# A mixture-of-experts layer: first blocks loaded after ten batches, results read back and added batch by batch

**Profiler page.** One profiled execution on the slowest core, in us unless ns is written; L12 is line 12 of the kernel. 1 busy time (PEld: TensorE's weight loads), 2 busy tenths in 40 slices (PEclk: granted clock), 3 DMA queues, 4 the chain that ended last, 5 costly groups with the idle time before them and its releaser, 6 DMA issues.

```text
span 238.1 us, 4100 instructions
## 1 busy us (share of the span) xinstructions
PE 137.2 (58%) x942; PEld 117.2 (49%) x943; DVE 151.3 (64%) x720; ACT 104.0 (44%) x328; POOL 145.8 (61%) x170
## 2 busy tenths in 40 slices
PE   7298796688787831100899996777495691000000
PEld 6176675576575721000897895676394580000000
DVE  5448999989898898301489984564464540002995
ACT  3266758698757641300465563434243431002330
POOL 4000677777777777771077777777777777750560
PEclk9659889999999995555699999999979977555555
DMA  4998111111111113512444453433343211108994
GB/s 113 298 296 243 39 45 57 48 55 53 50 59 46 57 56 99 170 56 66 95 123 112 125 140 94 117 91 114 86 111 99 56 42 37 39 9 273 349 289 148
DMA packets 30568, 26.53 MB, mean 111 GB/s; under 512 B 4396, under 2 KB 26673, under 8 KB 30544
## 3 DMA queue, kind: packets, MB, share of 16 engines
q1 hardware_dynamic: 22992, 14.90, 23.3%
q0 software_dynamic: 4352, 8.47, 11.0%
q10 hardware_dynamic: 3200, 2.90, 3.9%
HBM read 15.63 MB, written 12.21 MB: 117 GB/s over the span
## 4 chain that ended last, share of the span: by engine, by line
POOL 28%; DVE 24%; PE 16%; issue 15%; ACT 8%; DMA 7%; SPq 1%; POOLq 0%; DVEq 0%; ACTq 0%
POOL expert_results L351 25%; DVE xa L255 7%; ACT xn L401 3%; POOL expert_rows L334 3%; DMA expert_results<-ye,dst 3%; PE bank L976 3%; PE bank L899 2%; DMA yg<-expert_results 2%; DVE xa L598 2%; PE bank L842 2%; DVE st L605 2%; PE bank L878 2%; DVE xa L569 1%; DVE qsb L580 1%; PE bank L869 1%
## 5 line engine op out<-in xcount | busy, mean ns | idle before, releaser
L351 POOL DMA_INDIRECT expert_results<-ye,dst x72 | 71.6, 995 | 32.3 <-issue 19.5
L334 POOL DMA_INDIRECT expert_rows<-xf,slots x64 | 64.0, 1000 | 41.1 <-DVE slots L659 22.2
L976 PE MATMUL bank<-xeT,ew 128*128 128x128 f32 x288 | 42.3, 294 | 1.9 <-issue 1.1
L976 PEld LDWEIGHTS bank<-xeT,ew 128*128 128x128 f32 x288 | 38.3, 207 | 4.1 <-issue 3.9
L759 DVE TENSOR_SCALAR dst<-xe,eblk 128x1 uint32<-128x1 f32 x72 | 18.0, 266 | 35.1 <-DMA expert_results<-ye,dst 21.1
L988 PE MATMUL bank<-ew,hT 128*128 128x128 f32 x144 | 24.2, 294 | 14.0 <-DVE hT L766 14.0
L255 DVE SCALAR_TENSOR_TENSOR xa<-yg,wts,xa 128x128 f32<-128x128 f32 x48 | 16.4, 418 | 22.0 <-DMA yg<-expert_results 22.0
L988 PEld LDWEIGHTS bank<-ew,hT 128*128 128x128 f32 x144 | 19.9, 200 | 16.8 <-DVE hT L766 14.1
L748 DVE COPY ew<-ew_sb 128x384 f32 x72 | 24.5, 381 | 2.9 <-issue 2.8
L963 PE MATMUL bank<-ident,xe 128*128 128x128 f32 x72 | 14.9, 290 | 16.8 <-DMA xe<-expert_rows 16.7
L506 ACT ACTIVATE ye<-bank 128x256 f32<-128x256 f32 x36 | 13.8, 384 | 23.0 <-PE bank L988 20.9
(11 more groups left out here) (134 smaller groups left out, 263.7 us busy)
## 6 DMA issues: line engine op xcount, KB each, us to landing
xe<-expert_rows SPq DMA_DIRECT2D x72, 65.0 KB, 1.9
yg<-expert_results SPq DMA_DIRECT2D x4, 512.0 KB, 9.0
yg<-expert_results ACTq DMA_DIRECT2D x4, 512.0 KB, 9.9
out_dram<-xa SPq DMA_DIRECT2D x8, 256.0 KB, 3.1
xs<-in_L_attn_x_dram SPq DMA_DIRECT2D x2, 768.0 KB, 9.9
expert_results<-ye,dst POOLq DMA_INDIRECT x72, 2.3
expert_rows<-xf,slots POOLq DMA_INDIRECT x64
expert_rows<-expert_rows SPq DMA_DIRECT2D x8, 65.0 KB
```

What stands on the lines that cost most here:

```text
L334: nc.gpsimd.indirect_dma_start(out=xbuf, out_offset=bass.IndirectOffsetOnAxis(ap=slots[:, col:col + 1], axis=0), in_=xf[:, t, :], in_offse ...
L351: nc.gpsimd.indirect_dma_start(out=y2, out_offset=bass.IndirectOffsetOnAxis(ap=dst[:, v:v + 1], axis=0), in_=ye[:, v, :], in_offset=None, ...
L976: ins = mm(banks[2 + p % 2][:, (2 * c + u) * P:(2 * c + u + 1) * P], ew[:, slot_of(i, 2 * p + u, WR), c * D:(c + 1) * D], xeT[:, p % 2, u ...
```

**Starting point.**

- median of 3 runs: 240.03 us (239.59 to 240.09)
- profiled execution: 239.95 us, span 238.1 us
- VectorE busy: 151.3 us (64%)
- GpSimd busy: 145.8 us (61%)
- TensorE busy: 137.2 us (58%)
- ScalarE busy: 104.0 us (44%)
- chain of waits, by engine: GpSimd 28%, VectorE 24%, TensorE 16%, issue 15%

**Reference program.**

```python
x = L0_attn_x                                            # (16, 256, 128)
x = x + _L0_attn_ref(_layernorm(x), W_qkv, W_out, b_out)  # linear attention
x = x + _L0_ffn_ref(_layernorm(x), router_w, gate_w, up_w, down_w)

# _L0_ffn_ref: T = 4096 tokens, E = 16, K = 2, capacity = 640
probs = softmax(xf @ router_w); w, idx = top_k(probs, K)
keep = rank of the token in its expert < capacity;  w = where(keep, w, 0)
gate, up = xe @ gate_w[e], xe @ up_w[e]                   # the rows of each expert
out = (silu(gate) * up) @ down_w[e] * w
combined[token] += out                                    # two terms for each token
```

**Change tried.** Blocks now come in the order: the first 128 rows of each expert (16 blocks, two turns), then the other full blocks, then the partly filled ones. The first 16 are loaded as soon as the rows of ten batches have landed, and use the experts' weights in place. An expert with fewer than 128 rows after ten batches gives an empty block here, and its first block comes later. The table of the other blocks is computed on VectorE between the products of turn 0. The empty ends of the lists are written from SBUF by SyncE during turns 2 to 5. Counts at the end of each batch give the number of blocks to wait for; TensorE, after its last product, counts the landed blocks, and SyncE reads each batch back when its number is reached. VectorE makes all the additions (GpSimd and ScalarE had a quarter of the tiles before), and ScalarE stores each batch.

The diff, cut to its core:

```diff
+    EARLY = 10
+    FIRSTS = E // U
+    NFULL = -(-(K * NTOK - E * (BLK - 1)) // BLK)
+    TAILTURN = FIRSTS + (NFULL - E) // U
...
         @block.sync
-            empty_tails(sp, 0)
-            sp.wait_ge(T["rows"], 1)
-            turns = turns_of(sp)
-            first_rows = table_of(sp, row_i, 0, SPARE)
-            sp.wait_ge(d_tails, 16 * E)
-            sp.wait_ge(d_sc, 16 * NT * K)
-            load_turn(0, first_rows)
-            for i in range(1, STATIC):
-                load_turn(i, table_of(sp, row_i, i, SPARE))
...
-            sp.wait_ge(y_all, 1)
-            for g in range(0, NT // G, 2):
-                sp.dma_start(yg[:, G * g:G * g + G, :, :], y2_t[:, G * g:G * g + G, :, :]).then_inc(d_yg[g], 16)
-            for g in range(NT // G):
-                sp.wait_ge(f_out, (G - 1) * (g + 1))
-                sp.wait_ge(p_out, g + 1)
-                sp.dma_start(out_t[:, G * g:G * g + G, :], xa[:, G * g:G * g + G, 0:D]).then_inc(d_out, 16)
+            sp.wait_ge(T["firsts"], 1)
+            sp.wait_ge(d_sc_early, 16 * EARLY * TB * K)
+            for i in range(FIRSTS):
+                load_turn(i, table_of(sp, firstrow_i, i, SPARE))
+            sp.wait_ge(T["tail"], 1)
+            sp.wait_ge(T["rows"], 1)
+            sp.wait_ge(d_sc, 16 * (NB - EARLY) * TB * K)
+            for i in range(FIRSTS, STATIC):
+                if i == TAILTURN:
+                    sp.wait_ge(d_tails, 16 * E)
+                load_turn(i, table_of(sp, row_i, later(i), SPARE))
+                if i < TAILTURN:
+                    empty_tails(i - FIRSTS)
...
+            sp.wait_ge(T["lasts"], 1)
+            for g in range(NB):
+                sp.wait_ge(b_landed, sp.value_load(last_i[0:1, g:g + 1], min_val=1, max_val=E + MAXN))
+                sp.dma_start(yg[:, tiles(g), :, :], y2_t[:, tiles(g), :, :]).then_inc(d_yg[g], 16)
...
         @block.gpsimd
-            pool.wait_ge(T["tables"], 1)
-            turns = turns_of(pool)
             for i in range(STATIC):
                 scatter_turn(i)
+            turns = turns_of(pool)
             with pool.Fori(STATIC, turns) as i:
                 scatter_turn(i)
-            (waits for all results, then the sums of every fourth tile)
...
         @block.scalar
+            for g in range(NB):
+                act.wait_ge(f_out, TB * (g + 1))
+                act.dma_start(out_t[:, tiles(g), :], xa[:, tiles(g), 0:D]).then_inc(d_out, 16)
...
         @block.vector
+            def early_blocks():                        # in the first stage, after batch 10
+                dve.wait_ge(T["early_ps"], 1)
+                nc.vector.tensor_scalar(done[:, :], banks[6][:, 0:E], float(BLK), None, ALU.is_ge)
+                nc.vector.tensor_tensor(firstrow[:, :], done[:, :], rowc[:, 0:E], ALU.mult)
+                nc.vector.tensor_scalar(firstrow_i[:, :], firstrow[0:1, :], float(SPARE), None, ALU.add)
...
+                if now[1] == (0, 0):
+                    places()
+                if now[1] == (0, 1):
+                    rows_of_places()
+                if now[1] == (0, 3):
+                    tables()
+                if now[1] == (1, 2):
+                    blocks_of_batches()
+                if now[1] == (1, 3):
+                    last_blocks()
+                if now[1] == (2, 1):
+                    lasts_row()
...
             dve.wait_ge(T["wts"], 1)
+            for g in range(NB):
+                dve.wait_ge(d_yg[g], 16)
+                for j in range(TB * g, TB * g + TB):
                     add_choice(0, j, f_sum)
+                for j in range(TB * g, TB * g + TB):
+                    dve.wait_ge(f_sum, j + 1)
                     add_choice(1, j, f_out)
...
         @block.tensor
+            last_static = STATIC - YR // U
+            for v in range(YR):
+                pe.wait_ge(d_ye[v], 16 * (last_static * U // YR))
+            pe.sem_inc(b_landed, last_static * U)
+            for i in range(last_static, STATIC):
+                for u in range(U):
+                    pe.wait_ge(d_ye[slot_of(i, u, YR)], landed(pe, i, u, YR, 1))
+                    pe.sem_inc(b_landed, 1)
+            with pe.Fori(STATIC, turns_of(pe)) as i:
+                for u in range(U):
+                    pe.wait_ge(d_ye[u], landed(pe, i, u, YR, 1))
+                    pe.sem_inc(b_held, 1)
+                    pe.sem_inc(b_landed, 1)
```

More of the change, by code:

```diff
@@ L95, in linear_attention_moe @@
         step_f = sb("step_f", [P, LEV])
-        rowc_i = sb("rowc_i", [P, LEV, E], I32)
-        rowc = sb("rowc", [P, LEV, E])
+        rowc_i = sb("rowc_i", [P, NL], I32)
+        rowc = sb("rowc", [P, NL + E])
         tailrows = sb("tailrows", [P, W])
@@ L138, in linear_attention_moe @@
         tail_i = sb("tail_i", [P, E], I32)
[L139 to L143, removed]
+        done = sb("done", [P, E])
+        firstrow = sb("firstrow", [P, E])
+        firstrow_i = sb("firstrow_i", [1, E], I32)
+        whole_i = sb("whole_i", [P, E], I32)
+        whole = sb("whole", [P, E])
+        active = sb("active", [P, NL + E])
+        ones_l = sb("ones_l", [P, NL + E])
+        cum = sb("cum", [P, NL + E])
+        rowv = sb("rowv", [P, NL + E])
+        match = sb("match", [P, NL + E])
         rowp = sb("rowp", [P, 1])
@@ L147, in linear_attention_moe @@
         row_i = sb("row_i", [1, P], I32)
+        last = sb("last", [P, 1])
+        last_i = sb("last_i", [1, NB], I32)
         eblk_i = sb("eblk_i", [P, P], I32)
@@ L166, in linear_attention_moe @@
         S = {n: sem("a_" + n) for n in names}
-        d_sc = sem("d_sc")
-        t_names = ("cnt_ps tail active cum blocks turns rowv match rowp rows_ps rows eblk tables "
-                   "z ez esum rsum wraw rank_ps under kept wts").split()
+        d_sc_early, d_sc = sem("d_sc_early"), sem("d_sc")
+        t_names = ("early_ps done firstrow firsts cnt_ps tail full left levels whole active starts cum blocks turns rowv match rowp rows_ps rows eblk tables "
+                   "batch_ps in_batch last_in last last_ps lasts z zs ez esum rsum wraw rank_ps under kept wts").split()
         T = {n: sem("t_" + n) for n in t_names}
@@ L175, in linear_attention_moe @@
         b_held = sem("b_held")
-        y_all = sem("y_all")
-        d_yg = [sem(f"d_yg{g}") for g in range(NT // G)]
+        b_landed = sem("b_landed")
+        d_yg = [sem(f"d_yg{g}") for g in range(NB)]
         f_sum, f_out = sem("f_sum"), sem("f_out")
-        p_mul, p_sum, p_out = sem("p_mul"), sem("p_sum"), sem("p_out")
         d_out = sem("d_out")
@@ L207, in table_of, with later @@
                 skip_runtime_bounds_check_because="DVE makes the table from the experts' numbers and PITCH")[1]
[L209 to L220, removed]
+        def later(i):
+            return i - FIRSTS
         def turns_of(eng):
-            return eng.value_load(turns_i[0:1, 0:1], min_val=0, max_val=-(-MAXN // U) - MINTURNS) + MINTURNS
+            eng.wait_ge(T["tables"], 1)
+            return eng.value_load(turns_i[0:1, 0:1], min_val=0, max_val=FIRSTS - (-MAXN // U) - MINTURNS) + MINTURNS
         def pairs_to(eng, i, p):
@@ L241, in held, with in_turns @@
                 eng.sem_inc(b_held, 1)
-        def in_turns(eng, turns, step):
+        def in_turns(eng, step):
             for m in range(PAIRS * STATIC + 2):
                 step([(divmod(m - k, PAIRS) if 0 <= m - k < PAIRS * STATIC else None) for k in range(3)])
-            with eng.Fori(STATIC, turns) as i:
+            with eng.Fori(STATIC, turns_of(eng)) as i:
                 for m in range(PAIRS + 2):
                     step([((i, m - k) if 0 <= m - k < PAIRS else None) for k in range(3)])
-        def of_pool(j):
-            return j % G == G - 1
         def add_choice(k, j, signal):
@@ L297, in _, with empty_tails @@
-            for g in range(NT // G):
-                sp.wait_ge(f_out, (G - 1) * (g + 1))
-                sp.wait_ge(p_out, g + 1)
-                sp.dma_start(out_t[:, G * g:G * g + G, :], xa[:, G * g:G * g + G, 0:D]).then_inc(d_out, 16)
-            sp.wait_ge(d_out, 16 * (NT // G))
+            def empty_tails(part):
+                some = E // (TAILTURN - FIRSTS)
+                _, rows = nc.values_load_multi_w_load_instructions(
+                    tail_i[0:1, some * part:some * part + some], engines=[sp.engine], min_val=0, max_val=SPARE - BLK,
+                    skip_runtime_bounds_check_because="an expert keeps NTOK rows at most of its PITCH")
+                for r in rows:
+                    sp.dma_start(xbuf[bass.ds(r, BLK), :], tailrows[:, :]).then_inc(d_tails, 16)
@@ L303, in _ @@
+            with sp.Fori(STATIC, turns_of(sp)) as i:
+                load_turn(i, table_of(sp, row_i, later(i), SPARE))
+            sp.wait_ge(T["lasts"], 1)
+            for g in range(NB):
+                sp.wait_ge(b_landed, sp.value_load(last_i[0:1, g:g + 1], min_val=1, max_val=E + MAXN))
+                sp.dma_start(yg[:, tiles(g), :, :], y2_t[:, tiles(g), :, :]).then_inc(d_yg[g], 16)
```

(198 more changed lines are left out.)

57 lines of the change are left out of this document (17 added, 40 removed).

**Predicted.** GpSimd's back-to-back scatters were taken to bound the kernel. Additions ending at 213, plus 1.5 waiting and 2.7 to the end, give a 217 us span; less perhaps 1, plus 1.9 from span to time, about 218 us, between 213 and 224.

**Outcome.** Faster: a run takes 10.7% less time than it did.

The kernel takes 215.68 us (median of 10 runs, 211.96 to 218.01) against 240.06 us before (10 runs, 236.57 to 241.19). The ratio is 0.8926, 95% interval 0.8832 to 0.902; it is taken over the runs that lie within 1.5% of the fastest of their kernel, and the profiled execution of the kernel after, at 217.39 us with a span of 215.6 us, is slower than these.

The account below looks back on a forecast made before the run.

Parts of the forecast that it names:

- GpSimd goes on at 108.7 us: Between row and result scatters: early blocks' results lie ready, so GpSimd continues at about 108.7 instead of 119.1, 10.4 us less.
- The 72 scatters take as long as before, end near 202 and have landed by 204 us: GpSimd's result scatters: the same 72, following one another every 1.30 us, ending near 202 and landed by 204.
- VectorE is free at 186.6 and has its first batch at 191: After VectorE's last hidden product, shifted by 10.4 us to 186.6: the first batch read back arrives 4 to 5 us later.
- An addition costs 0.34 us on VectorE: Additions at the end: VectorE makes all 64 at 16.44 / 48 = 0.34 us each, 21.9 us in all.
- perhaps 1: Additions at the end: perhaps 1 us less in the span because GpSimd's additions no longer disturb VectorE's.
- The last batches cost VectorE a wait of 1 or 2 us: Last four or five batches: rows in partly filled blocks landing up to 204, arrival near 207 to 209, wait 1 or 2 us.
- the sum: Whole span: additions to 213, plus 1.5 waiting and 2.7 after the last addition, 217 us, less perhaps 1.
- The path at the end: Kernel's end: from the first batch at 191 through 21.9 us of VectorE additions to 213, plus 1.5 us waiting.
- The way to a slower kernel: Early blocks not through before GpSimd is free, nearly every batch waiting for the last block: 245 us; chance of slower 0.02.

**Why the prediction was right.**

**The main cause.** GpSimd's indirect scatters, 64 of rows and 72 of results at one in 1.28 to 1.31 us, set the pace of the kernel, and the change filled the two stretches in which GpSimd and the rest waited for one another. The step from the last row scatter to the first result scatter went from 11.6 to 1.3 us, and the tail behind the last result scatter from 26.7 to 14.2 us: 10.3 and 12.5 us. With the first blocks made to wait for all rows again the kernel took 225.32 us, and GpSimd was idle for 10.74 us at that step; with the reading back made to wait for the last block it took 226.24 us, and the tail was 24.5 us; with both 234.67 us; all on a chip where the kernel before took 239.49. The same kernel with neither wait took 216.23 us there, with its blocks loaded after thirteen batches.

**GpSimd goes on at 108.7 us: right.** It went on at 108.35. The first results lay ready from 101 us, so there were 7 us to spare: with the blocks loaded 13 us later, and the first result ready some 2.5 us later when counted from the first row scatter, the step still took 1.27 us. That is all that this part can give: GpSimd has no gap left there that an earlier load could close.

**The 72 scatters take as long as before, end near 202 and have landed by 204 us: right.** The last ended at 201.37 + 1.14 = 202.5, and the one that the last batches waited for had landed at 204.1.

**VectorE is free at 186.6 and has its first batch at 191: nearly.** It was free at 184.9 and had its batch at 189.1.

**An addition costs 0.34 us on VectorE: mis-sized.** 64 of them were busy for 17.7 us, 0.28 each. (A single one is recorded with 342 to 352 ns, but the next begins before it ends: back to back, with both waits put in, 64 took 16.89 us, one in 0.26.) The 0.34 was 16.44 us divided by 48 in the kernel before, where GpSimd added a quarter of the tiles at the same time (ns min/median/max, first and last start):

```profile
L255 DVE SCALAR_TENSOR_TENSOR xa<-yg,wts,xa x48: 337/340/609, 219.0 to 235.1; 128x128 f32<-128x128 f32 x48
L371 POOL TENSOR_TENSOR xa<-yg,xa x8: 500/504/601, 219.7 to 230.0; 128x128 f32<-128x128 f32 x8
L373 POOL TENSOR_TENSOR xa<-yg,xa x8: 453/454/455, 220.2 to 230.6; 128x128 f32<-128x128 f32 x8
```

Of VectorE's 48 additions 16 took 535 to 609 ns, each of them beside additions of GpSimd, which made 16 as well. The other 32 took 337 to 352 ns, also those with a ScalarE instruction beside them. So VectorE's additions were slowed beside GpSimd's, and 48 x (418 - 340) ns = 3.7 us were lost, 418 being the mean. The prediction had set aside "perhaps 1" us for this. The Trainium skill (SBUF — State Buffer, section "SBUF: two separate sides") says that a VectorE instruction with two SBUF inputs and a GpSimd one that reads SBUF share a pair of ports as an exclusive lock: whichever starts first has it for the whole instruction, and the other waits. The trace of before agrees as far as it goes: the 16 were longer by 195 to 269 ns, less than one of GpSimd's additions.

**The last batches cost VectorE a wait of 1 or 2 us: too little.** After a first wait of 4.2 us it waited 6.5 us more for batches, and the last three came at 210.1, not at 207 to 209. The results that they waited for were there at 204.1, as forecast. But four batches waited for the same scatter, and SyncE issued their reads one after another between 204.36 and 207.6, for which the sum had no term. The second of them was issued at 205.34 and took 4.73 us, and VectorE went on behind it. The scatter itself landed after 4.01 us, where the last one of before took 2.11; that it was the scatter before the last made up for it. Reads, scatters and stores now use the DMA engines together, as the stretches of the kernel after show (busy time by engine, granted clock, DMA share, GB/s):

```profile
186.00:199.00 13.00, 0.00 (x0) 0.00 (x0) 8.52 (x31) 0.38 (x1) 9.95 (x11) 0.63 0.86 260
199.00:213.00 14.00, 0.00 (x0) 0.00 (x0) 8.89 (x34) 0.00 (x0) 2.90 (x3) 0.50 0.74 223
```

In the same stretches of the kernel before, the share was 0.15 and 0.11.

**The path at the end: not the sum's, and the number is right in part by luck.** The prediction went from the first batch at 191 through 21.9 us of additions and 1.5 us of waiting to 214.5, or 213.5 with the 1 us set aside. The additions ended at 213.3, but 189.1 + 17.7 + 6.5 us is how they got there. These terms are not independent: at 0.34 us each, the first 52 additions would have ended at 189.1 + 52 x 0.34 = 206.8, still ahead of 210.1, so most of the 4.2 us saved on additions turned into waiting. What set the end was the transfers, 204.1 + 1.2 + 4.7 us, and the twelve additions of the last three batches, 3.2 us. At 0.34 us each these twelve would have ended near 214.2. Both are estimates from these rows; no run had the slower additions. The span came out at 215.6 for 216 to 217.

**Where the tail's gain comes from: the sum did not divide it.** It has two parts. Reading under the scatters is worth 24.5 - 14.2 = 10.3 us, or 12.3 by the tail of the run with thirteen batches, 12.2 us. The tail's new form is worth 2.2 to 3.4 us: with nothing overlapped it took 24.5 us with the blocks early and 23.3 with them late, instead of 26.7. In the run with both waits the first read starts 1.2 us after the last scatter's start instead of 2.6 (GpSimd waited for every block and told the others; now the batches wait for the last block that holds a row of theirs), and the first addition starts 3.0 us after the read instead of 5.0, with pieces of 256 KB instead of 512. The additions themselves gained nothing there: VectorE alone took 16.9 us for 64, three engines together 16.4.

**The way to a slower kernel: it didn't come.** It had VectorE alone adding 64 x 0.34 us behind the last block, with no early start, at 245 us. That kernel, with both waits put back, took 234.67 us, mainly for three reasons: its additions took 16.9 instead of 21.9 us, its first batch came 3.0 instead of 5 us after the read, and its row scatters began 2.2 us earlier than in the kernel before.

**What to carry to other kernels.**

When one engine issues things at a fixed interval, cut the span at its first and last issue of each kind: what lies between is its work, and a reordering can only gain in the gaps and at the end. A gap can be closed from outside by work that is ready a little early; once it is ready, more haste buys nothing. A duration read where three engines share a job isn't the duration of one engine alone, and transfers that were moved under others took longer here, so read both again from the stretch they will run in. And look at what ends last: time that an engine saves ahead of a transfer it has to wait for is not gained.

**What the runs showed that was not expected.**

Result scatters that are issued while batches are read back land later. In the kernel after, those between 186 and 203 us landed 3.7 us after their start in the median (2.1 to 4.3); with the reads made late, those between 187 and 200 us landed after 2.1 to 2.2. The share of the DMA engines from 186 to 199 us was 0.86 in the one and 0.09 in the other. A late landing is not always due to this: in the kernel before, one scatter at 185.44 took 4.12 us with no batch being read back. GpSimd's interval changed little: from 188.00 to 201.37, under the reads, it was (201.37 - 188.00) / 10 = 1.34 us, against 1.28 with the reads late.

The start of the kernel differed between executions by as much as 2.6 us without an edit that touches it. In the stretch of 12 to 25 us the granted TensorE clock had a mean of 0.74 and 0.76 of full speed in the profiled executions after and before, where the first row scatter started at 25.7 and 25.3 us; in the four experiments it was 0.87 to 1.00, and the scatter started at 23.1 to 23.4. Without an edit to it no other row of the table changes as much, so the difference stays in the total. The order of these values is seen in six executions, and the four with the earlier start were measured together, on one chip; what made the clock differ was not tried.
